# Starting each slot of VectorE with the previous chunk's eviction, in a sparse convolution with its residual

## The edit

VectorE's slot t now begins with `residual` of t-1, and `combine` is done for t+1 instead of t+2, in two pairs, one ahead of `cross` of the first quad and one behind it. `cross` of the second quad stands between `sparse` (the masked x) and `threshold`. `keep_var` moves from the slot `means_at` into the next one, behind `residual`, and `channel_stats` stands right behind `finish_tuples`. The separate late slot of the first image is folded in. The other engines' programs are untouched.

```diff
-            def combine(c, i, p, k, lows):
...
+            def transform(c, p, k):
+
+                ring = (p * CHUNKS + k) % 2
+                d = [x16[:, :, k * CROWS + n:k * CROWS + n + CROWS - 1:2, :] for n in range(4)]
+                return v16[:, ring], d
+
+            def combine_inner(c, i, p, k, lows):
 
                 dve.wait_ge(lo_done, lows)
...
+                dve.wait_ge(quad_done, QUADS * (c - 1))
+                v, (d0, d1, d2, d3) = transform(c, p, k)
+                V.tensor_tensor(v[:, 1], d1, d2, ALU.add)
+                V.tensor_tensor(v[:, 2], d2, d1, ALU.subtract)
+
+            def combine_outer(c, i, p, k):
+
+                v, (d0, d1, d2, d3) = transform(c, p, k)
+                V.tensor_tensor(v[:, 0], d0, d2, ALU.subtract)
+                V.tensor_tensor(v[:, 3], d3, d1, ALU.subtract).then_inc(v_done, QUADS)
...
+            def before(p, s):
+
+                m = CHUNKS * p + s - 1
+                return m % CHUNKS, m // CHUNKS % 2
+
+            def slot(i, b, p, s, t):
+                more = exists(t + CHUNKS)
+                late = b == 0 and s == means_at(b)
+                if t > HEAD:
+                    residual(t - 1, *before(p, s))
+                if s == use_at(b) and more:
+                    keep_var(b + 1, bank_set(p, s - 1, -1))
+                if t > HEAD and exists(t + 1):
+                    combine_inner(t + 1, *ahead(i, p, s, 1), t + 3 if exists(t + 2) else t + 2)
                 cross(t, 0)
...
+                if t > HEAD and exists(t + 1):
+                    combine_outer(t + 1, *ahead(i, p, s, 1))
+                if late:
+                    sparse(t + 3, *ahead(i, p, s, 3))
+                    keep_means(b + 1, 1 - p, bank_set(p, s, -1))
+                    low(t + 3, *ahead(i, p, s, 3))
                 if exists(t + 4):
                     compare(t + 4, *ahead(i, p, s, 4))
-                if s == means_at(b) and more:
+                if s == means_at(b) and more and not late:
                     keep_means(b + 1, 1 - p, bank_set(p, s, -1))
                 if s == use_at(b) and more:
                     keep_scale(b + 1, 1 - p)
-                if exists(t + 3):
+                if exists(t + 3) and not late:
                     sparse(t + 3, *ahead(i, p, s, 3))
-                if exists(t + 4):
-                    threshold(t + 4, *ahead(i, p, s, 4))
                 if t == LAST:
                     last_residual(s, p, 0)
                 cross(t, 1)
-                if exists(t + 3):
+                if exists(t + 4):
+                    threshold(t + 4, *ahead(i, p, s, 4))
+                if exists(t + 3) and not late:
                     low(t + 3, *ahead(i, p, s, 3))
                 if s == means_at(b) - 1 and more:
 
                     finish_tuples(b + 1, sums_before(b + 2, 0))
-                if s == means_at(b) and more:
-                    keep_var(b + 1, bank_set(p, s, -1))
-                if exists(t + 2):
-
-                    dve.wait_ge(quad_done, QUADS * (t + 1))
-                    combine(t + 2, *ahead(i, p, s, 2), t + 4 if exists(t + 3) else t + 3)
-                if s == means_at(b) - 1 and more:
                     channel_stats()
...
-                else:
-                    residual(t, s, p)
```

More of the change, by code:

```diff
@@ L681, in low @@
                                        op0=ALU.mult, op1=ALU.subtract).then_inc(lo_done, 1)
-            def combine(c, i, p, k, lows):
-                dve.wait_ge(lo_done, lows)
[L687 to L692, removed]
+            def transform(c, p, k):
[3 more added lines that the diff above has]
+            def combine_inner(c, i, p, k, lows):
+                dve.wait_ge(lo_done, lows)
+                dve.wait_ge(quad_done, QUADS * (c - 1))
[6 more added lines that the diff above has]
+                V.tensor_tensor(v[:, 3], d3, d1, ALU.subtract).then_inc(v_done, QUADS)
             def combine_half(c, q):
@@ L854, in _ @@
             combine_half(3, 1)
-            def late_slot(i, b, p, s, t):
-                cross(t, 0)
[L858 to L862, removed]
-                threshold(t + 4, *ahead(i, p, s, 4))
-                keep_var(b + 1, bank_set(p, s, -1))
-                dve.wait_ge(quad_done, QUADS * (t + 1))
-                combine(t + 2, *ahead(i, p, s, 2), t + 4)
-                residual(t, s, p)
[L869 to L874, removed]
+            def before(p, s):
[10 more added lines that the diff above has]
+                    combine_inner(t + 1, *ahead(i, p, s, 1), t + 3 if exists(t + 2) else t + 2)
+                cross(t, 0)
+                if t > HEAD and exists(t + 1):
[4 more added lines that the diff above has]
+                    low(t + 3, *ahead(i, p, s, 3))
                 if exists(t + 4):
                     compare(t + 4, *ahead(i, p, s, 4))
-                if s == means_at(b) and more:
+                if s == means_at(b) and more and not late:
                     keep_means(b + 1, 1 - p, bank_set(p, s, -1))
```

## The program it belongs to

```python
def _gn(v, G=32, eps=1e-5):
    ...
    m = jnp.mean(g, axis=(2, 3, 4), keepdims=True)
    s = jnp.var(g, axis=(2, 3, 4), keepdims=True)
    return ((g - m) / jnp.sqrt(s + eps)).reshape(v.shape)

def _L0_conv_ref(x, weight, bias_p):
    xs = sparsify_input(x)      # keeps the 2 largest magnitudes of each 4 channels
    ws = sparsify_weight(weight)
    out = jax.lax.conv_general_dilated(xs, ws, window_strides=(1, 1), padding=((1, 1), (1, 1)), ...)
    return out + bias_p[None, :, None, None]

x = x + _L0_conv_ref(_gn(x), L0_conv_weight, L0_conv_bias_p)
```

## The kernel as it stood

| what | value |
|---|---|
| median of 3 runs | 1907.21 us |
| the profiled execution's own time | 1906.77 us |
| its span | 1905.0 us |
| TensorE (PE) busy | 1842.2 us, 97% |
| VectorE (DVE) busy | 1791.7 us, 94% |
| ScalarE (ACT) busy | 1393.7 us, 73% |
| share of PE in the chain that ended last | 94% |
| granted TensorE clock, mean of the span | 0.996 |

### One profiled run, no edit

The page is one execution under the profiler, slowest core; times in us unless marked ns, Lnnn a source line. Parts: engine busy times, 40 slices in busy tenths (PEclk is TensorE's granted clock), DMA queues, the critical chain, the costliest instruction groups (busy, mean ns, idle before and its releaser), DMA issues.

```text
span 1905.0 us, 25503 instructions
## 1 busy us (share of the span) xinstructions
PE 1842.2 (97%) x9727; PEld 952.7 (50%) x9727; DVE 1791.7 (94%) x1993; ACT 1393.7 (73%) x1689; POOL 123.0 (6%) x242
## 2 busy tenths in 40 slices
PE   1979999999999999999999999999999999999999
PEld 0435455555555555555555555555555555555554
DVE  8999999999999999999999999999999999999982
ACT  6877777777778777777777778777777777775542
POOL 1000000000000000000000000000000000000000
PEclk9989999999999999999999999999999999999999
DMA  7545555555555545555555555555555555553311
GB/s 274 189 151 200 173 190 188 169 189 179 189 179 186 190 170 190 183 187 187 174 189 173 191 184 182 191 172 190 178 187 186 181 189 169 189 170 125 131 74 78
DMA packets 162202, 336.40 MB, mean 177 GB/s; under 512 B 75744, under 2 KB 133216, under 8 KB 162080
## 3 DMA queue, kind: packets, MB, share of 16 engines
q0 software_dynamic: 32192, 205.08, 29.2%
q1 hardware_dynamic: 129888, 129.69, 22.6%
HBM read 206.24 MB, written 102.76 MB: 162 GB/s over the span
## 4 chain that ended last, share of the span: by engine, by line
PE 94%; DVE 2%; ACT 1%; issue 1%; DMA 1%; SPq 0%; POOL 0%; ACTq 0%; DVEq 0%; POOLq 0%
PE banks L928 91%; PE banks L985 2%; DMA xs<-x 1%; ACT junk L443 0%; DVE x L680 0%; ACT x L388 0%; DMA xb<-x 0%; SPq L277 0%; ACT xb L380 0%; DVE v L703 0%; DVE v L704 0%; DVE tmp L647 0%; DVE tmp L648 0%; DVE v L705 0%; POOL xs L322 0%
## 5 line engine op out<-in xcount | busy, mean ns | idle before, releaser
L928 PE MATMUL banks<-x,w_hi 128*128 128x444 f16 (+3 forms) x4032 | 834.5, 352 | 0.0
L928 PE MATMUL banks<-v,w_sum 128*128 128x444 f16 (+1 forms) x2688 | 585.0, 354 | 12.9 <-issue 10.2
L928 PEld LDWEIGHTS banks<-x,w_hi 128*128 128x128 f16 x4032 | 395.4, 98 | 367.7 <-issue 2.7
L443 ACT ACTIVATE junk<-xs,shift 128x1792 f16<-128x1792 f32 x216 | 384.2, 1779 | 43.5 <-DVE shift L565 35.6
L928 PEld LDWEIGHTS banks<-v,w_sum 128*128 128x128 f16 x2688 | 263.7, 99 | 256.2 <-issue 14.3
L417 ACT ACTIVATE xs<-banks,w_pow 128x448 f32<-128x448 f32 x224 | 139.9, 625 | 269.9 <-PE banks L985 269.8
L928 PE MATMUL banks<-v,w_lo 128*128 128x444 f16 (+1 forms) x1344 | 328.3, 353 | 2.8 <-ACT m L405 2.8
L928 PE MATMUL banks<-v,w_hi 128*128 128x444 f16 (+1 forms) x1344 | 328.6, 354 | 0.0
L680 DVE SCALAR_TENSOR_TENSOR x<-z,params,x 128x1792 f16<-128x1792 f32 x112 | 233.2, 2082 | 19.7 <-ACT x L388 19.5
L674 DVE SCALAR_TENSOR_TENSOR z<-xs,params,mask_c 128x1792 f32<-128x1792 f32 x112 | 232.8, 2078 | 0.0
L668 DVE TENSOR_TENSOR mask_b<-xb,tmp 128x1792 uint8<-128x1792 f32 x111 | 224.8, 2025 | 3.8
(11 more groups left out here) (90 smaller groups left out, 1224.8 us busy)
## 6 DMA issues: line engine op xcount, KB each, us to landing
xs<-x POOLq DMA_DIRECT2D x112, 896.0 KB, 4.8
xb<-x SPq DMA_DIRECT2D x444, 224.0 KB, 3.3
out<-xs POOLq DMA_DIRECT2D x111, 896.0 KB, 3.8
mask_c<-mask_b SPq DMA_DIRECT2D x448, 56.0 KB, 1.9
xs<-x SPq DMA_DIRECT2D x4, 224.0 KB, 4.0
v<-weight SPq DMA_DIRECT2D x1, 576.0 KB, 3.6
out<-xs POOLq DMA_DIRECT2D x1, 448.0 KB, 2.8
out<-xs SPq DMA_DIRECT2D x1, 448.0 KB, 2.5
```

What stands on the lines that cost most here:

```text
L443: nc.scalar.activation(junk[:, :], xs[:, p, pix(k)], ACT.Square if square else ACT.Identity, bias=shift[:, 0:1], scale=1.0, accum_out=sums ...
L928: return nc.tensor.matmul(dst[:, :, u:v], w, src[:, :, u + dx:v + dx], start=start, stop=stop, skip_group_check=True)
```

## Measured

The kernel needs nearly the same time, 0.41% more.

| | before | after |
|---|---|---|
| median | 1907.07 us (6 runs, 1905.86 to 1907.46) | 1914.21 us (6 runs, 1913.93 to 1915.64) |
| span of the profiled execution | 1905.0 us | 1912.3 us |
| granted TensorE clock, mean of the span | 0.996 | 0.997 |

The kernel became slower by 7.1 us: the ratio is 1.0041, with a 95% interval of 1.0031 to 1.0052.

What follows compares the result with a forecast made beforehand. The prediction took TensorE to bound the kernel. Added read-out waits less removed snapshot waits gave about +10 us, taken as +8: 1915 us expected, between 1903 and 1920, with chance 0.66 for slower by over 0.2%.

Steps and rivals of the forecast that it cites:

- TensorE sets the pace: Whole kernel: TensorE, 97% busy and 94% of the chain, bounds it; VectorE, 94% busy, matters only where TensorE waits for it.
- The prediction's gain: Snapshot products between 140 and 1890 us: 28 TensorE waits go, 0.18 us each, about 5 us in all.
- The prediction's loss: Variance's read-out, now behind the even rows' eviction: TensorE waits about 1 us, once for each of 15 images.
- The sum: Whole kernel: 15 x 1.0 - 28 x 0.18 = about +10 us, taken as +8 for overlap counted twice.
- The strongest way to the other side: Statistics slot: VectorE arrives early enough, read-out in time, only the 28 waits go: 1902 us; faster by over 0.2% had 0.14.

## Afterwards

### Why the prediction was right

**The main cause.** The change put the even rows' eviction, 1.06 us net, ahead of the variance's read-out, which a step of TensorE waits for once per image. From VectorE's wait for ScalarE's sum, one slot earlier, to the read-out it has no idle time (17.32 us before, 18.39 us after), and the kernel before had only 0.42 us between the read-out's end and TensorE's weight load. So TensorE waits: in 13 of 15 images its product came 0.97 us after it was due, in the first 1.16 us and in the last 0.21 us, and the kernel went from 1907.07 to 1914.21 us. Two runs show that this is the cost. With the read-out put ahead of the eviction again, and every other part of the change kept, the kernel took 1901.16 us. With the eviction alone moved ahead of the read-out in the old order, it took 1914.40 us.

**TensorE sets the pace, and VectorE counts only where TensorE waits for it.** Right. The new order gives VectorE more idle time: it waits for ScalarE's snapshot (38 us in sum) and for the end of a quad (25 us). With the read-out in time, such waits were still 33 and 26 us, and TensorE was not held up by them.

**The prediction's gain: TensorE's 28 waits for VectorE's subtracted snapshots go, and each is worth 0.18 us and not the 0.46 us that its row shows.** Right. They are gone from the trace after the change. In the run with the read-out ahead of the eviction, an image took 114.04 us against 114.43 us before: 0.39 us for two waits, 0.195 us each. By the row's figure the gain would have been 0.9 us per image. That there are two per image holds for 13 images; two of the 28 stand elsewhere, and the last image has none.

**The prediction's loss: the read-out becomes late by about 1 us for 15 images.** Right, and close in size. From VectorE's wait for ScalarE to the read-out it took 1.07 us longer than before, with 1.06 us forecast, and TensorE lost 0.97 us in 13 images. Counted over all 15, less the 0.10 us that the first image lost before too, it is 13.9 us where 15 us was forecast: the last image lost only 0.21 us, because VectorE has 0.76 us less to do there on the way to the read-out.

**The sum.** The terms gave +10 us, of which +8 was taken, on the ground that a waiting weight load loses some overlap; +7.1 us was measured. Such an effect is there, but it is small: the weight load came 1.12 us late and its product 0.97 us. About half of these 0.15 us is made up by the 0.07 us from the read-out's end to the load, which the sum left out, so the loss per image stayed close to the forecast 1 us.

Three other things brought the sum down. The waits cost 13.9 us and not 15, the 28 snapshot waits gave 5.5 us and not 5, and 0.9 us came from the start. There both kernels have the same wait of TensorE, 9.2 us near 100 us, and behind it the granted clock is 0.50. Between 112 and 114 us it was back at 1.00 in the trace after the change and at 0.62 in the trace before, and TensorE came to the first statistics' product at 126.23 us instead of 127.13 us. TensorE's program is the same in both kernels. With the read-out moved still later, in a program that is the changed one up to there, the clock of that window was 0.54: so this microsecond differs from trace to trace and is no gain of the change. Together that is 13.9 - 5.5 - 0.9 = 7.5 us, where the span grew by 7.3 us. That the forecast came so close is in part luck.

**The strongest way to the other side was the read-out being in time after all, with 1902 us.** Its price was right: 1901.16 us when the read-out was ahead of the eviction. Its condition was not met: in every image but the first VectorE waits for ScalarE's sum one slot earlier, in the image read closely 1.36 us before and 1.31 us after, and sets out for the read-out only when that sum is there. Whether an earlier sum would bring the read-out in time was not run.

What stays open is why the clock came back earlier in one trace than in another.

### What to carry to other kernels

Before an instruction that another engine waits for is moved behind a bulk one, compare its margin, from its end to the waiting engine's next instruction, with the bulk instruction's time; here 0.42 us stood against 1.06 us. Here the small result on which the bounding engine waits belonged at the front of the slot, with the bulk work behind it: so ordered, the kernel took 1901.16 us, 0.3% less than before the change. And a wait on a pipelined engine is priced by when the next instruction was due, not by the idle time in its row: 0.46 us in the row was 0.19 us of time.

### What the runs showed of the hardware that was not expected

The granted clock fell behind longer waits of TensorE, once it worked again. With waits of about 1 us once per image the clock stayed at 1.00 between 300 and 1710 us. With the read-out moved further back, behind two more of VectorE's instructions, the waits were 2.8 us in the row, and behind every second of them the clock fell from the 2.4 GHz level (1.00) to the 1.2 GHz level (0.50). In the image read closely it fell some 1.1 us after TensorE had resumed (481.33 us) and came back between 485 and 486 us. Why only every second wait brings a fall stays open. Each fall cost 1.7 us on top of the wait, so 15 waits that grew by 30 us in sum made the kernel 42.6 us slower than the changed one (1956.82 against 1914.21 us).

The Trainium skill, page "TensorE: Matmul & The Clock Gate", section "What's actually happening", says that the gate sets the clock by how busy the array has been of late, with half rate and full rate as the two states that one sees. The trace agrees as to the two levels, 0.50 and 1.00.
